# Folding two layer norms into weights and scale factors in a gated cross-attention and expert kernel

## The edit

`x` is transposed as it is loaded. The mean is taken out of the weights: from every column of the summed Wq and of `gate_w` the column's mean over the 512 inputs is subtracted. The factor 1/std of the first norm goes into the scale that VectorE applies to the scores. The logits come from two products added in PSUM, the transposed `x` times the centred gate (`xg`), and `oT` times (Wo times the gate) (`wog`), and are then multiplied by 1/std of `x2`. `xn2` is still made and stored for the experts, but not transposed. Routing moves to earlier slots.

```diff
-        T_XT = [26, 27, 28, 30]
-        T_XT_OUT = [26, 27, 29, 31]
-        T_L4, T_L4_OUT, T_LOGIT = 31, 32, 33
-        T_GATE, T_CHOSEN, T_EITHER, T_RATIO, T_INFO, T_RANK, T_SLOT = 34, 35, 36, 37, 38, 41, 42
-        T_ROUTE = [43, 44, 45, 46]
+        T_LOGIT = [13, 21]
+        T_LOGIT_OUT, T_SCALED = 22, 24
+        T_GATE, T_CHOSEN, T_EITHER, T_RATIO, T_INFO, T_RANK, T_SLOT = 25, 26, 27, 28, 29, 30, 31
+        T_ROUTE = [32, 33, 34, 35]
...
-                ("q", 0, 0), ("c", 2, 1), ("c", 3, 1), ("X", 0, 0), ("X", 1, 0), ("k", 0, 1), ("X", 2, 0),
-                ("X", 3, 0), ("v", 0, 1)]
+                ("q", 0, 0), ("c", 2, 1), ("c", 3, 1), ("g", 0, 0), ("k", 0, 1), ("v", 0, 0)]
...  GpSimd, for each batch
-                for t in range(NT):
-                    nc.gpsimd.tensor_scalar(xn[:, t], of[:, t], rstd[:, t:t + 1], shift[:, t:t + 1],
-                                            ALU.mult, ALU.add).then_inc(xn_set, 1)
+                nc.gpsimd.tensor_scalar(scale[r % 2][:], rstd[:], -SCALE, None, ALU.mult).then_inc(scale_set, 1)
...  VectorE
-                            nc.vector.tensor_tensor_reduce(probs[:, h], s_ps[:, h], mask_bias[:, q], -SCALE,
+                            nc.vector.tensor_tensor_reduce(probs[:, h], s_ps[:, h], mask_bias[:, q],
+                                                           scale[b % 2][:, q:q + 1], 1e30, ALU.add, ALU.min, row_min[:, h]).then_inc(masked, 1)
...
+                        for t in range(NT):
+                            last = nc.vector.scalar_tensor_tensor(logits[:, t], gl[:, t], rstd2[:, t:t + 1], gate_b[:],
+                                                                  ALU.mult, ALU.add)
...  TensorE, for each batch
+                elif what == "g":
+                    pe.wait_ge(a_hi, count_at(n, "x", ND - 1))
+                    for c in range(ND):
+                        last = nc.tensor.matmul(bank[c * HD:(c + 1) * HD], gate_w[:, c], xT[:, c], start=True, stop=True)
...
+                    if it := due(s, b, par, lives, T_LOGIT):
+                        for i in range(HQ):
+                            nc.tensor.matmul(logit_ps[:, t * E:(t + 1) * E], xg[pp][:, t * P:(t + 1) * P], pick[:],
+                                             start=True, stop=False)
+                            last = nc.tensor.matmul(logit_ps[:, t * E:(t + 1) * E], oT[:, i * P:(i + 1) * P], wog[:],
+                                                    start=False, stop=True)
...
-                        for c in range(ND):
-                            last = turn(ring_bank("X", q)[:, c * P:(c + 1) * P], xn2[:, q, c * P:(c + 1) * P])
-                        last.then_inc(xn2T_made, 1)
...
-                        for c in range(ND):
-                            last = nc.tensor.matmul(y_ps[c * HD:(c + 1) * HD, :], gate_w[:, c], xn2T[:, c],
-                                                    start=True, stop=True)
...
-                        for t in range(NT):
-                            last = nc.tensor.matmul(logit_ps[:, t * E:(t + 1) * E], l4[:, t * P:(t + 1) * P], pick[:],
-                                                    start=True, stop=True)
...  TensorE, once: column sums of Wq and of the gate, and Wo times the gate
+                                for c in range(ND):
+                                    last = nc.tensor.matmul(y_ps[:, 0:P], ones[:], wq_sum[:, c],
+                                                            start=(c == 0), stop=(c == ND - 1))
+                                last.then_inc(summed, 1)
...
+                        for c in range(ND):
+                            last = nc.tensor.matmul(y_ps[:, P:P + HD], ones[:], gate_w[:, c],
+                                                    start=(c == 0), stop=(c == ND - 1))
+                        last.then_inc(summed, 1)
...
+                        for c in range(ND):
+                            last = turn(y_ps[:, c * P:(c + 1) * P], wo[:, c * P:(c + 1) * P])
+                        last.then_inc(wo_turned, 1)
+                        pe.wait_ge(woT_set, 1)
+                        for c in range(ND):
+                            last = nc.tensor.matmul(y_ps[:, 0:E], woT[:, c], gate_w[:, c, 0:E],
+                                                    start=(c == 0), stop=(c == ND - 1))
+                        last.then_inc(wog_made, 1)
```

More of the change, by code:

```diff
@@ L116, in attention_phase @@
         rstd = sb("rstd", [P, NT])
-        shift = sb("shift", [P, NT])
+        scale = [sb(f"scale{i}", [P, NT]) for i in range(2)]
         probs = sb("probs", [P, 4, S])
@@ L129, in attention_phase @@
         mean_var2 = sb("mean_var2", [P, NT, 2])
-        rstd2 = sb("rstd2", [P, HQ])
+        rstd2 = sb("rstd2", [P, NT])
         shift2 = sb("shift2", [P, HQ])
         xn2 = sb("xn2", [P, NT, D])
-        xn2T = sb("xn2T", [P, ND, S])
-        l4 = sb("l4", [P, S])
+        xg = [sb(f"xg{i}", [P, S]) for i in range(2)]
+        gl = sb("gl", [P, NT, E])
         logits = sb("logits", [P, NT, E])
@@ L175, in attention_phase @@
         padded = sem("padded")
-        x_in = sem("x_in")
-        x_early_in = sem("x_early_in")
+        x_in = [sem(f"x_in{i}") for i in range(2)]
+        gate_in = sem("gate_in")
+        summed = sem("summed")
+        wo_turned = sem("wo_turned")
+        woT_set = sem("woT_set")
+        wog_made = sem("wog_made")
+        wog_set = sem("wog_set")
         ctx_in = sem("ctx_in")
@@ L241, in attention_phase @@
         T_LATE, T_LATE_OUT = 4, 5
-        LOADS = 5
+        LOADS = 4
         NCONST = 16
-        PREPARE_AT = {(-1, 2): "q", (-1, 3): "mask", (0, 6): "wo"}
+        PREPARE_AT = {(-1, 2): "q", (-1, 3): "mask", (0, 1): "gate", (0, 6): "wo"}
         GD, GP = 11, 5
@@ L299, in ring_free @@
                 of = b + r // len(RING)
-                if isinstance(of, int) and of < -1:
+                if of < -1:
                     return
-                seq = {"X": of - 1, "late": of}.get(what, of + 1)
-                if not isinstance(seq, int) or 0 <= seq < BATCHES:
+                seq = of if what == "late" else of + 1
+                if 0 <= seq < BATCHES:
                     break
-            if what == "X":
-                since(eng, xn2T_set, seq * NT + k + 1)
-            elif what == "late":
+            if what == "late":
                 since(eng, late_out, seq + 1)
             else:
-                since(eng, a_hi, count_at(seq, what, k))
+                since(eng, a_hi, count_at(seq, what, k) if seq else NA)
         x_v = a["x"].rearrange("b (t p) d -> b p t d", p=P)
@@ L338, in leaves @@
             if b < 0:
-                return [(A_STEPS.index(step), 0, 0) for step in FIRST_STEPS] if slot == 0 else []
+                return [(A_STEPS.index(step), 0, 0) for step in FIRST_STEPS[:-1]] if slot == 0 else []
             if b == 0:
                 main = False
+                if slot == 1:
+                    return [(A_STEPS.index(FIRST_STEPS[-1]), 0, 0)]
             return [(j, b + 1 - at // UNITS, par if at // UNITS else 1 - par) for j, at in enumerate(A_OUT)
@@ L355, in await_turned, with measures @@
             since(eng, pT_dve, b * len(DVE_TURNS) + n_dve)
[L357 to L367, removed]
+        def measures(b, slot, slots):
+            return [(b + 1, slots.index(slot))] if 0 <= b < BATCHES - 1 and slot in slots else []
         block = ctx.enter_context(nc.Block(no_gpsimd_drain=True))
@@ L393, in emit @@
                     if isinstance(b, int) and b < 0 and s == 2:
-                        sp.wait_ge(xn_set, NT)
-                        sp.dma_start(x_sb[:], x_v[2]).then_inc(x_in, 16)
                         for to, of in loads:
                             sp.dma_start(to, of).then_inc(rest_in, 16)
-                    if s == T_LOAD and 0 <= b < BATCHES - 3:
-                        since(sp, xn_set, (b + 3) * NT, passed)
-                        sp.dma_start(x_sb[:], x_v[b + 3]).then_inc(x_in, 16)
+                    if s == T_LOAD and b + 3 < BATCHES:
+                        sp.wait_ge(a_made, count_at(b + 1, "x", ND - 1))
+                        sp.wait_ge(aggr_set, (b + 2) * NT)
+                        sp.dma_start(x_sb[:, (b + 3) % 2], x_v[b + 3]).then_inc(x_in[(b + 3) % 2], 16)
                     if s == 10 and not (isinstance(b, int) and b + 2 >= BATCHES):
@@ L484, in emit @@
                 for s in range(UNITS):
-                    if isinstance(b, int) and b < 0 and s == 1:
-                        normalise(0)
+                    if b < 0 and s == 1:
+                        score_scale(0)
                     if it := due(s, b, par, lives, T_WIDE):
@@ L499, in emit @@
                         since(pool, xn2_set, k * HQ, passed)
-                        layernorm_scale(rstd2[:], shift2[:], mean_var2[:, q, 0], mean_var2[:, q, 1],
+                        since(pool, logits_set, bb)
+                        layernorm_scale(rstd2[:, q], shift2[:], mean_var2[:, q, 0], mean_var2[:, q, 1],
```

(92 more changed lines are left out.)

87 lines of the change are left out of this document (29 added, 58 removed).

## The program it belongs to

```python
# per batch; 16 query heads are summed in groups of 4, so 4 heads of 32
q = layernorm(x) @ Wq_summed            # (512, 128)
k, v = ctx @ Wk, ctx @ Wv
attn = softmax(where(mask, q k^T, -inf) / sqrt(32))
x2 = x + tanh(g_xattn) * (attn v) @ Wo
h = layernorm(x2)
logits = h @ gate_w + gate_b            # 8 experts
# top 2 experts; rank of a token in its expert by a running count; 1280 places each
out = x2 + tanh(g_ffn) * sum over chosen experts of weight * (relu(h @ w1 + b1) @ w2 + b2)
```

## Baseline

| what | value |
|---|---|
| median of 3 runs | 2448.65 us (2445.55 to 2452.0) |
| the profiled execution's own time | 2453.43 us |
| its span in the profile | 2451.5 us |
| TensorE matmuls (PE) busy over the span | 96% |
| VectorE (DVE), ScalarE (ACT), GpSimd (POOL) busy | 61%, 54%, 52% |
| PE busy from 500 to 600 us, in the attention phase | 97.73 of 100 us |
| PE busy from 650 to 720 us, the end of the attention phase | 31.6 of 70 us |
| mask, factor and row minimum of one unit on DVE (L665) | 687 ns, and 83 ns for the accumulator |
| exponential of one unit on ACT (L592) | 711 ns, and 187 ns for the accumulator |

### Profiler output for the unedited kernel

One profiled execution on the slowest core, in us unless ns is written; L12 is line 12 of the kernel. 1 busy time (PEld: TensorE's weight loads), 2 busy tenths in 40 slices (PEclk: granted clock), 3 DMA queues, 4 the chain that ended last, 5 costly groups with the idle time before them and its releaser, 6 DMA issues.

```text
span 2451.5 us, 39083 instructions
## 1 busy us (share of the span) xinstructions
PE 2350.9 (96%) x14145; PEld 1958.1 (80%) x14145; DVE 1500.5 (61%) x2526; ACT 1333.2 (54%) x2259; POOL 1280.0 (52%) x1440
## 2 busy tenths in 40 slices
PE   6999989999839999999999999999999999999998
PEld 4666656666428999999999989999998999999997
DVE  3677667776535656656565565656666565665653
ACT  3666656666425555555555555555555555555553
POOL 2355646564464565555556455565645545565451
PEclk9999999999859999999999999999999999999999
DMA  9444535343233244352534434353443435334342
GB/s 217 150 145 128 147 104 152 117 147 104 82 92 108 77 122 108 95 125 75 133 87 111 121 83 125 87 120 99 99 121 94 113 95 113 104 101 114 91 92 46
DMA packets 265038, 272.47 MB, mean 111 GB/s; under 512 B 38641, under 2 KB 171537, under 8 KB 264849
## 3 DMA queue, kind: packets, MB, share of 16 engines
q1 hardware_dynamic: 241600, 227.31, 32.5%
q0 software_dynamic: 22192, 42.15, 9.0%
q10 hardware_dynamic: 1056, 0.52, 0.1%
HBM read 209.97 MB, written 59.98 MB: 110 GB/s over the span
## 4 chain that ended last, share of the span: by engine, by line
PE 67%; POOL 1%; DVE 1%; DMA 1%; issue 0%; ACT 0%; SPq 0%; ACTq 0%; POOLq 0%; DVEq 0%
PE y_ps L67 12%; PE y_ps L68 12%; PE y_ps L69 11%; PE bank_x L945 6%; PE bank_x L944 6%; PE bank_x L943 6%; PE bank_z L943 3%; PE bank_z L945 3%; PE bank_z L944 3%; PE bank_y L945 1%; PE bank_y L943 1%; PE bank_y L944 1%; PE bank_y L1417 1%; DMA w_raw<-in_w 0%; DMA y_sb<-xn_table,take 0%
## 5 line engine op out<-in xcount | busy, mean ns | idle before, releaser
L67 PE MATMUL y_ps<-w_hi,h_lo 128*128 128x512 f32 x1280 | 509.6, 398 | 1.7 <-DVE h_lo L1338 1.6
L68 PE MATMUL y_ps<-w_lo,h_hi 128*128 128x512 f32 x1280 | 504.0, 394 | 0.0
L69 PE MATMUL y_ps<-w_hi,h_hi 128*128 128x512 f32 x1280 | 498.9, 390 | 0.0
L1149 POOL TENSOR_TENSOR w_raw<-w_raw 128x256 f32<-128x256 f32 x127 | 130.0, 1024 | 557.1 <-DMA w_raw<-in_w 557.1
L1338 DVE SCALAR_TENSOR_TENSOR h_lo<-c_sb,h_hi 128x640 fp32r<-128x640 f32 x256 | 251.9, 984 | 110.7 <-ACT h_hi L1246 110.6
L943 PE MATMUL bank_x<-x_hi,w_lo 128*128 128x320 f32 x1024 | 314.8, 307 | 4.2 <-DVE x_lo L1332 2.9
L945 PE MATMUL bank_x<-x_hi,w_hi 128*128 128x320 f32 x1024 | 317.1, 310 | 0.0
L944 PE MATMUL bank_x<-x_lo,w_hi 128*128 128x320 f32 x1024 | 316.2, 309 | 0.0
L1318 DVE TENSOR_TENSOR w_lo<-w_raw,w_hi 128x1792 fp32r<-128x1792 f32 x128 | 277.0, 2164 | 56.9 <-ACT w_hi L1211 56.4
L69 PEld LDWEIGHTS y_ps<-w_hi,h_hi 128*128 128x128 f32 x1280 | 240.5, 188 | 54.5
L67 PEld LDWEIGHTS y_ps<-w_hi,h_lo 128*128 128x128 f32 x1280 | 240.4, 188 | 37.7 <-DVE h_lo L1338 2.9
(11 more groups left out here) (163 smaller groups left out, 5000.3 us busy)
## 6 DMA issues: line engine op xcount, KB each, us to landing
w_raw<-in_w SPq DMA_DIRECT2D x256, 256.0 KB, 5.0
w_raw<-in_w SPq DMA_DIRECT2D x128, 512.0 KB, 4.0
ctx_sb<-in_ctx SPq DMA_DIRECT2D x16, 1024.0 KB, 6.0
x_again<-in_x SPq DMA_DIRECT2D x64, 256.0 KB, 3.5
out_rows<-x SPq DMA_DIRECT2D x64, 256.0 KB, 2.1
xn_table<-xn SPq DMA_DIRECT2D x64, 256.0 KB, 2.3
x_sb<-in_x SPq DMA_DIRECT2D x15, 1024.0 KB, 6.0
out_rows<-zeros SPq DMA_DIRECT2D x10, 256.0 KB, 5.2
```

Of the source, the lines that this page charges most:

```text
L67: nc.tensor.matmul(out, w_lo, x_hi, start=start, stop=False)
L68: nc.tensor.matmul(out, w_hi, x_lo, start=False, stop=False)
L69: return nc.tensor.matmul(out, w_hi, x_hi, start=False, stop=stop)
```

## A guess before measuring

TensorE's fixed-order queue was taken to bound the attention phase. 2448.65 - 21 (steady part) - 8 (end) + 7 (start) gave about 2427 us; likeliest 2426 us, between 2414 and 2439.

## On the chip

The kernel now needs 1.6% less time.

The changed kernel takes 2410.36 us (median of 4 runs, 2407.23 to 2410.76) against 2450.32 us before (4 runs, 2445.55 to 2452.28). The ratio is 0.9836, with a 95% interval of 0.9823 to 0.9849: 40 us faster.

What follows compares the result with a forecast made beforehand.

Steps and rivals of the forecast that it cites:

- TensorE's share: Attention phase: transposes and copy wait removed, 28 + 13 us, logit matmuls doubled, 15 us; about 26 us less.
- new waits on exponentials: Attention phase: less other work stands between scores and their transposes, so 5 us of the gain are taken back.
- the strongest case against the change: Scores: four groups a batch each wait 0.76 us, adding 49 us, about 2475 us; chance of slower by over 0.3% 0.04.
- The start: Start of the kernel: column sum and subtraction 3 us, centred gate and turned Wo some 4 us; 7 us added.
- GpSimd was put off the path: Attention phase: GpSimd's normalising of x is off TensorE's path; no size given.
- The end of the phase: Chain from x2 to the logits falls from 13.5 to about 5.5 us, so the last route comes 8 us earlier.
- the steady part: Attention batches: 28 + 13 - 15, about 26 us less; 21 us after 5 us taken back for exponential waits.

## Review

### Why the prediction was right and wrong

The forecast was 2426 us, 22.65 us less than before. Measured were 2410.36 us against 2450.32, 40 us less. The main cause is the one forecast, work taken off TensorE's queue: with the 16 transposes a batch put back the changed kernel took 24 us more. What the forecast missed is above all a tile from GpSimd, `inv_wide` (1 over the softmax's sums, widened), which TensorE waited for in the kernel before: with that tile made elsewhere and nothing else changed, the kernel before became 12 us faster.

**The direction and TensorE's share were right.** The forecast said that TensorE bounds the attention phase and that what leaves its queue leaves the time: 16 transposes a batch and a wait of 0.76 us gone, the small logit matmuls doubled, 26 us less over 16 batches, or 1.6 us a batch. Measured: a batch takes 37.08 us in place of 38.83, and batches 1 to 14 together are 23.1 us shorter. With 16 transposes a batch put back as plain work, without any wait, the kernel took 24 us more and the period was again 38.83 us. This is the main cause of the measured gain of 40 us.

**The new waits on exponentials did not come.** 5 us were taken back because less work stands between scores and their transposes, and the strongest case against the change priced such waits at 49 us. In the middle batches of the changed kernel TensorE is busy for 222.52 of 222.52 us. The gate product and the logits now stand in the gaps that the transposes left.

**The start was priced about right; the one trace shows less.** 7 us were added for centring the weights and turning Wo. In the two traces the time up to the end of batch 0 grew by only 2.1 us, from 73.6 to 75.7: the first scores came 1.2 us earlier (TensorE waited 2.8 us for the summed Wq and 0.9 us for the centred one, against 5.0 us for the sum before), and batch 0 was 3.3 us longer, 2.1 us of it the wait for the centred gate. But the wait for the summed Wq is 5.5 to 7.4 us in the traces of the four other kernels that start in this way (the changed kernel with 16 transposes a batch put back, with `inv_wide` on VectorE, with late routes, and with late routes and `inv_wide` on VectorE). Up to the end of batch 0 these take 78.5 to 82.1 us, without the 1.75 us of the transposes put back, and the kernel before with `inv_wide` on VectorE takes 73.5. The start thus costs between 2 and 8 us, and the forecast's 7 lie within.

**The step that failed: GpSimd was put off the path.** The forecast said that GpSimd's normalising of `x` is off TensorE's path, and had no term for TensorE's waits for GpSimd or for the moved routes. In the kernel before, the 8 route DMAs of a batch (10.2 us of GpSimd's queue) stood right ahead of `inv_wide`, which TensorE needs for the next batch, with 0.3 us to spare: one pause of 7.6 us in the routes made TensorE idle for 7.05 us, and with the lowered clock behind it the batch was 9.5 us longer. The waits of that trace have it, 12.5 us for `inv_wide` in three times, 7.0 us in one. It is no accident of one trace: with `inv_wide` made on VectorE and nothing else changed, the kernel before became 12 us faster (2442.2 against 2454.35 us), although the pause was still in its trace; and all eight kernels traced pause at the same route. The change moves the routes 11 slots ahead, to where GpSimd has time until the next `inv_wide`, and the same edit made in the changed kernel brought nothing (2410.11 us). The pause is also shorter there, 2.9 us, for a reason that stays open; at its old length it would by estimate still make TensorE wait some 2.4 us. With the routes moved 9 slots later in the changed kernel it took 2497.16 us, though 40 us of that stay when `inv_wide` is made on VectorE: some 27 us of them, by the trace, come from a wait of VectorE for the landed routes in the middle batches.

**The end of the phase was priced too low.** 8 us were forecast, from the chain between `x2` and the logits alone. Batch 15 and the stretch behind it, up to the last route, became 15.7 us shorter. Half of that is `inv_wide` again: with it on VectorE the kernel before needs 46.8 us from the last scores to the last route, not 52.8, and its last batch is 1.5 us shorter. Most of the rest is the chain. In the changed kernel, in answer to the rows at 674.41, 687.95 and 704.48 us of the kernel before:

```profile
634.06 0.69 DVE L708 TENSOR_TENSOR x<-y_ps,x_again 128x512 f32<-128x512 f32 x1 [0.34 <-PE y_ps L890]
...
635.51 0.18 DVE L700 BATCH_NORM_AGGREGATE mean_var<-stats 128x2 f32<-128x6 f32 x1
...
639.00 0.97 POOL L542 DMA_INDIRECT slot_table<-info,slot_i  x1 [0.30 <-issue]
640.04 0.23 POOL L461 TENSOR_SCALAR rstd<-mean_var 128x2 f32<-128x2 f32 x1
...
641.50 1.08 DVE L721 SCALAR_TENSOR_TENSOR logits<-gl,rstd,gate_b 128x8 f32<-128x8 f32 x4 [5.81 <-POOL rstd L464]
...
658.25 0.97 POOL L542 DMA_INDIRECT slot_table<-info,slot_i  x1 [0.30 <-issue]
```

From `x2` to the logits it takes 7.4 us, where 5.5 were forecast and 13.5 taken before, so the chain gave 6 of the 8 us; from `x2` to the last route 24.2 us against 30.1. The statistics are ready at 635.7 and the 1/std starts at 640.04, when GpSimd has issued the last route of batch 14: 4.3 us of the chain still stand behind GpSimd's queue.

**The first norm's fold brings little by itself.** Alone in the kernel before it made 6 to 7 us (2448.6 against 2454.35 us, ratio 0.9972), none of it in the ordinary middle batches (38.89 us each), and part of it in batch 8, which took 45.19 in place of 48.32 us because GpSimd came to its routes earlier. So even GpSimd's normalising was not wholly off the path. It is the second norm that takes work off TensorE, and it can do so because `x` is transposed unnormalised: that one transpose now serves both products.

In all: of the 46.0 us between the two traces, 23.1 us are TensorE's shorter queue in batches 1 to 14, 9.5 us the pause that no longer reaches TensorE, 15.7 us the end of the phase, and 2.1 us go back at the start (the last 0.2 us lie behind the attention phase). Against the forecast that is 2 us more in the steady part (21 after the 5 taken back), 9.5 for which there was no term, 8 more at the end, and 5 less paid at the start of this trace. The medians are 40 us apart and not 46; a start as long as in the four other kernels would account for 3 to 6 us of the difference.

### What to carry to other kernels

An in-order engine at 52% busy can be on the path of the one at 96%: look at what stands ahead of each tile that the bounding engine waits for, and how much slack there is between its issue and its need, not at the busy share. A wait that shows once in a trace may come in every execution; a second trace of any kernel with the same order of work helps to tell. When work leaves the bounding engine's queue and nothing new is waited for, its start-to-start time is the gain, here 0.109 us for a float32 transpose of 128 x 128.

### What the runs showed of the hardware

- GpSimd's queue paused once in each of the eight traces, and always ahead of the 43rd indirect DMA of 128 rows of 8 bytes, where the gap is else mostly 0.30 us: by 2.92, 3.12 and 3.82 us in the three kernels with early routes, and by 4.33, 6.23, 6.76, 7.07 and 7.63 us in the five with late ones, 4.33 with the first norm folded alone. Its cause is not settled. The Trainium skill, "DMA: Bandwidth & Descriptors", section "SWDGE vs HWDGE vs iDMA", says that GpSimd writes the descriptors of its DMAs into rings in SBUF; no run here shows whether such a ring was full.
- An indirect DMA of this size holds GpSimd for 0.97 us, with 0.30 us to the next, so 8 of them are 10.2 us of an in-order queue.
- Each of the two instructions of a small float32 matmul with 8 columns costs TensorE about as much as a transpose of 128 x 128: 8 instructions in 0.81 us here, 0.10 us each, against 0.109.
- The row minimum with its factor read from a tile took VectorE 747 ns, with a constant factor 687 ns: 15 us more over the kernel, off the path.
